# Ternary feed-forward weights by scaling and rounding in place, with the sign pass on ScalarE between the context-output splits

## The chip, the cores and the metric

The kernel runs on one Trainium2 chip, on 8 cores at once, each core with one element of a batch of 8 and with all weights. Nothing is exchanged between cores. The metric is the device time of the slowest core in microseconds (us); a verdict of faster or slower is given from 2% on.

Names of the engines in profile rows: PE is TensorE (matrix products and transposes into the accumulation memory PSUM), PEld its weight load, DVE is VectorE, ACT is ScalarE, POOL is GpSimd, SP is the queue that issues nearly all DMAs. Each engine works through its own instructions in order and waits on semaphores.

## The reference, cut to what matters

A decoder block for x of 512 tokens by 512: self-attention, cross-attention to 64 context rows, and a feed-forward part, each behind a layer norm and added to x. The change touches the weights of the feed-forward part:

```python
def weight_quant(w):
    scale = jnp.clip(jnp.mean(jnp.abs(w)), EPS)
    q = jnp.clip(jnp.round(w / scale), -1.0, 1.0) * scale
    return w + jax.lax.stop_gradient(q - w)
...
gate = h_bitlinear(hidden_states, w_gate)
up = h_bitlinear(hidden_states, w_up)
return h_bitlinear(jax.nn.silu(gate) * up, w_down)
```

So each of the three matrices (512 x 2048) becomes one scale, its mean magnitude, times a matrix of −1, 0 and 1: 0 where the magnitude is under half the scale.

## The kernel before

The program is written engine by engine, in a fixed order by hand; semaphores carry the dependences. Tokens lie in four tiles of 128 rows (index `t`). The stages follow one another: projections and self-attention; the output projection and layer norm; cross attention; the feed-forward part, in which four tiles run as a pipeline.

**The weights.** The three matrices, gate (number 0), up (1) and down (2), are loaded one after another into one buffer, `wst`, in four quarters of 128 x 2048 (`load_ffn`, L259; each quarter waits until the same quarter of the matrix before has been used, by the count of `ternary`). For each quarter ScalarE writes the sign into an 8-bit matrix (`gate_w`, `up_w`, `down_w`; `signs`, L848), then the magnitude over `wst` in place, with the sum of each row on the side (`sums`, L855). When a matrix has its four sums, PE adds them over the partitions with a product by ones (`sum_weights`, L452), VectorE makes the scale and half of it (`thresholds`, L1101), and then for each quarter one pass on VectorE, `ternary` (L1111), compares the magnitude with the half scale and multiplies with the sign.

**Where these passes stand.** Up: ScalarE's sign and magnitude passes stand behind the last exponentials of self-attention, three quarters there and the last one in the middle of the latent queries; VectorE's passes stand behind `latent_low(1)` (two), between `mask_and_centre(0)` and `rotate_queries(1)`, and behind `denominators(1)`. Down: ScalarE's passes stand between the cross-attention exponentials; VectorE's four passes behind `ffn_xt_low(0)`, `ffn_ln(2)` and, two of them, inside the first tile of the feed-forward pipeline.

**Cross attention.** PE makes latent queries of two tiles at a time (`latent_queries(half)`), ScalarE copies them out (`qc`) and VectorE takes the rest that the copy rounds away (`latent_low`, `qc_lo`). Then `rope_queries(half)` (L561) makes eight pairs of heads on PE into four banks of PSUM in turn, and VectorE's `rotate_queries(half)` (L1184) takes each pair with two products, `xc` and `xs` (L1193, L1194), after which PE may use the bank again. `cross_scores(t)` on PE, `mask_and_centre(t)` on VectorE, `cross_exp(t)` on ScalarE, `denominators(t)` on VectorE, the normalisation on GpSimd (L1585), `cross_transposes(t)` on PE, `cross_evacuate(t)` on ScalarE with `cross_low(t)` on VectorE, and `cross_out(t)` on PE follow. Products in two parts need a rounded matrix and its rest: for keys `ak_hi` on ScalarE and `ak_lo` on GpSimd, for the context outputs the eight splits `vp_hi` (L1022) and `vp_lo` (both rests by L1571).

**The feed-forward pipeline.** For each tile, transposes (`xT3`, copied by ScalarE, and its rest `xT3_lo` by VectorE, L1267; rows of the trace call them xT and xT_lo), a Hadamard product (`ffn_rotate`), scales (`ffn_scales`, with `gdiag`, L1263), integers, gate and up products in four groups, `sg` (L1276) on VectorE, the Silu `sgate` on ScalarE (L929), `hid` on VectorE (L1287), three levels of sums and differences shared by VectorE and GpSimd, a second Hadamard product, second integers and the down product. The places of the steps in the first tile are:

```python
if t < NT:
    ffn_silu(t, (0, 1))
...
if t + 1 < NT:
    ffn_intT(t + 1)
if t + 2 < NT:
    ffn_xt(t + 2)
if t < NT:
    ffn_silu(t, (2, 3))
```

(ScalarE, from L1043.) VectorE's part of the same tile, before: `sg` of groups 0 and 1, a `ternary`, `hid` of group 0, `xT_lo`, `sg` of group 2, `hid` of group 1, a `ternary`, `sg` of group 3.

Of the kernel before, what the change touches and what calls it, by code (L numbers as in the profile page):

```python
# [88 lines left out]
def block_kernel(nc, x, seg, ctxT, wq, wk, wv, wo, wkvc, wdq, wuqT, wqr, wuk, wkr2, wkrs2, wuv, wox,  # L89
                 gateT, upT, downT, had, rope_self, rope_cross, krope, iota, ident, out):  # L90
    ctx = ExitStack()
    with ctx:
# [737 lines left out]
        def _(act):  # L830
# [212 lines left out]
            for t in range(NT + 3):  # L1043
                if t < NT:
                    ffn_silu(t, (0, 1))
                if t >= 3:
                    ffn_integers2(t - 3)
                if t + 1 < NT:
                    ffn_intT(t + 1)
                if t + 2 < NT:  # L1050
                    ffn_xt(t + 2)
                if t < NT:
                    ffn_silu(t, (2, 3))
                if t + 2 < NT:
# [621 lines left out]
```

## Time and profile before

| what | us |
|---|---|
| median of the runs shown (2 runs, 356.47 to 357.99) | 357.23 |
| time of the profiled execution | 353.39 |
| span of its slowest core (core 4) | 351.9 |
| spans of the eight cores | 340.5 to 351.9 |

The profiled execution is one of its own; its span runs from the first to the last instruction of the slowest core, and 1.5 us of its time lie around the span. All rows of the trace are of core 4, in us from the span's start. A row of a timeline has the start, the time taken, the engine, the line of the kernel, the operation with its output and inputs, and, in brackets, how long the engine stood idle before it and what ended that.

### The profile page before, as it was taken

The page shows a single profiled execution, that of the slowest core. Times are in us where ns is not written, and L with a number is a line of the kernel's source. Part 1 is how long each engine was busy: PE and PEld are TensorE (multiplying, and loading weights), DVE is VectorE, ACT ScalarE, POOL GpSimd, SP SyncE. Part 2 cuts the span into 40 slices and gives each one's busy share as a digit, 9 for nine tenths or more (in the row PEclk, how much of TensorE's full clock was granted, in tenths as well). Part 3 has the DMA queues.
Part 4 walks back from the last instruction along what each step waited for, and adds up shares of the span by engine and source line. Part 5 has one row for each costly group of instructions (what it writes and reads, how often), then busy time and mean ns, then how long its engine had stood idle before and what let it go on. Part 6 is the DMA issues. An engine that isn't in the chain of part 4 may idle for free.

```text
span 351.9 us, 5066 instructions; the slowest of 8 cores (340.5 to 351.9 us)
## 1 busy us (share of the span) xinstructions
PE 303.2 (86%) x2018; PEld 222.7 (63%) x2018; DVE 266.0 (76%) x354; ACT 162.5 (46%) x198; POOL 144.7 (41%) x106
## 2 busy tenths in 40 slices
PE   6999789978288978879989999998998859778795
PEld 6888778623045322223479989987898758765472
DVE  2588001995169989986456998899989999999952
ACT  1621131214558556849846473663352431525541
POOL 2288211010000638750625992414007387949200
PEclk9899757995678799999999999999999998989989
DMA  7999997999930090303100352300000000000001
GB/s 161 286 248 258 194 216 189 131 262 321 332 108 0 6 326 32 121 1 85 64 2 2 86 175 99 119 2 0 2 1 2 3 2 0 2 2 30 0 30 61
DMA packets 17222, 34.82 MB, mean 99 GB/s; under 512 B 1872, under 2 KB 6480, under 8 KB 15920
## 3 DMA queue, kind: packets, MB, share of 16 engines
q1 hardware_dynamic: 16672, 33.46, 35.4%
q0 software_dynamic: 528, 1.05, 1.1%
q8 instruction: 16, 0.26, 0.3%
q14 instruction: 6, 0.05, 0.1%
HBM read 28.67 MB, written 1.05 MB: 84 GB/s over the span
## 4 chain that ended last, share of the span: by engine, by line
PE 34%; DVE 31%; DMA 13%; issue 9%; SPq 5%; POOL 4%; ACT 3%; ACTq 0%; DVEq 0%; POOLq 0%
DMA wuv_sb<-in_wuv 6%; DMA wst<-in_gateT 5%; SPq L257 5%; PE ps L557 4%; PE ps L559 3%; PE ps L558 3%; DVE negmax L1141 3%; PE ps L476 3%; DVE sg L1276 2%; PE ps L466 2%; DVE hid_b L1299 2%; DVE gmax L1315 2%; PE ps L420 2%; PE ps L549 2%; DVE hid L1287 2%
## 5 line engine op out<-in xcount | busy, mean ns | idle before, releaser
L1141 DVE TENSOR_REDUCE negmax<-ps 128x2 f32<-128x1024 f32 x32 | 36.9, 1217 | 38.9 <-PE ps L476 38.9
L883 ACT ACTIVATE pt<-ps 128x1024 f32<-128x1024 f32 x32 | 31.6, 1022 | 18.8 <-PE ps L494 7.4
L1563 POOL TENSOR_TENSOR psum<-pt,pt 128x1024 f32<-128x1024 f32 x4 | 12.3, 3080 | 49.9 <-ACT pt L883 37.7
L476 PE MATMUL ps<-ks,qs 96*128 96x512 f32 x64 | 23.6, 484 | 1.8 <-DVE negmax L1141 1.8
L668 PE MATMUL ps<-had_sb,hid 128*128 128x128 f32 x128 | 18.8, 307 | 7.4 <-DVE hid L1287 3.4
L494 PE MATMUL ps<-qs,ks 98*128 98x512 f32 x64 | 22.9, 469 | 2.2 <-ACT pt L883 1.5
L494 PEld LDWEIGHTS ps<-qs,ks 98*128 98x128 f32 x64 | 11.1, 204 | 19.7 <-ACT pt L883 16.6
L859 ACT ACTIVATE wst<-wst 128x2048 f32<-128x2048 f32 x12 | 23.0, 1914 | 0.3
L668 PEld LDWEIGHTS ps<-had_sb,hid 128*128 128x128 f32 x128 | 17.2, 215 | 8.8 <-DVE hid L1287 3.8
L653 PE MATMUL ps<-fqT,gate_w 128*128 128x128 bf16 x256 | 17.8, 225 | 4.5 <-DVE sg L1276 4.4
L929 ACT ACTIVATE sgate<-sg 128x512 f32<-128x512 f32 x16 | 10.0, 631 | 24.5 <-DVE sg L1276 24.5
L476 PEld LDWEIGHTS ps<-ks,qs 96*128 96x128 f32 x64 | 12.4, 215 | 14.1 <-DVE negmax L1141 9.5
L653 PEld LDWEIGHTS ps<-fqT,gate_w 128*128 128x128 fp8e4 x256 | 15.7, 101 | 5.9 <-issue 5.8
L447 PE MATMUL ps<-wox_sb,vT 128*64 128x512 f32 x32 | 12.2, 852 | 8.1 <-ACT vp L834 6.0
L1571 POOL TENSOR_TENSOR vp_lo<-vp,vp_hi 128x512 fp32r<-128x512 f32 x8 | 17.1, 2170 | 4.1 <-ACT vp_hi L1022 4.1
L507 PE MATMUL ps<-pt,vw 128*32 128x512 f32 x128 | 17.9, 632 | 0.0
L653 PE MATMUL ps<-fqT,up_w 128*128 128x128 bf16 x256 | 17.8, 225 | 0.0
L1585 POOL TENSOR_TENSOR ex<-ex,xrec 128x1024 f32<-128x1024 f32 x4 | 9.5, 2392 | 18.9 <-DVE xrec L1233 18.9
L1603 POOL TENSOR_TENSOR hid_b<-hid 128x512 f32<-128x512 f32 x8 | 14.3, 1789 | 6.2 <-DVE hid L1287 5.9
L1614 POOL TENSOR_TENSOR hid<-hid_b 128x1024 f32<-128x1024 f32 x4 | 9.4, 2347 | 15.7 <-DVE hid_b L1299 15.7
L653 PEld LDWEIGHTS ps<-fqT,up_w 128*128 128x128 fp8e4 x256 | 15.8, 101 | 0.0
L1180 DVE RECIPROCAL rcp<-ps 128x512 f32<-128x512 f32 x4 | 13.4, 3350 | 2.6 <-PE ps L524 2.6
(191 smaller groups left out, 836.2 us busy)
## 6 DMA issues: line engine op xcount, KB each, us to landing
wox_sb<-in_wox SPq DMA_DIRECT2D x8, 512.0 KB, 13.3
wst<-in_gateT SPq DMA_DIRECT2D x4, 1024.0 KB, 19.2
wst<-in_upT SPq DMA_DIRECT2D x4, 1024.0 KB, 6.9
wst<-in_downT SPq DMA_DIRECT2D x4, 1024.0 KB, 6.0
qs<-parts SPq DMA_DIRECT2D x12, 256.0 KB, 13.1
wuqT_sb<-in_wuqT SPq DMA_DIRECT2D x1, 1536.0 KB, 17.3
ks<-parts SPq DMA_DIRECT2D x6, 256.0 KB, 12.1
xcur<-in_x SPq DMA_DIRECT2D x4, 256.0 KB, 5.7
```

Source lines behind the costliest of these rows:

```text
L257: sp.dma_start(dst, src).then_inc(sems[name], 16)
L476: mm = pe.matmul(ps[:, b0 + u, :], qs[0:96, h + u, t * P:(t + 1) * P], ks[0:96, h // 2, :], start=True, stop=True)
L494: mm = pe.matmul(ps[:, b0 + u, :], ks[0:98, pair, kt * P:(kt + 1) * P], qs[0:98, 2 * pair + u, :], start=True, stop=True)
L507: mm = pe.matmul(ps[HD * strip:HD * (strip + 1), b, :], vw[:, kt, g * HD:(g + 1) * HD], pt[(8 * c + 2 * kt + strip // 2) % 6][:, 512 * (st ...
L557: pe.matmul(to, a, b, start=start, stop=False)
L653: mm = pe.matmul(ps[:, b, u * P:(u + 1) * P], w[:, c, f:f + P], fqT[:, t % 2, c, :], start=c == 0, stop=c == KC - 1)
L668: mm = pe.matmul(ps[:, b, u * P:(u + 1) * P], hid[t % 3][:, 4 * g + u, :], had_sb[:, 0, 0:P].bitcast(F32), start=True, stop=True)
L859: act.activation(wst[:, cols], wst[:, cols], ACT.Abs, accum_out=wabs[:, n, quarter:quarter + 1]).then_inc(sems["wabs"], 1)
L883: act.activation(pt[j % 6][:, :], ps[:, b0:b0 + 2, :].rearrange("p b q -> p (b q)"), ACT.Exp, scale=SELF_SCALE).then_inc(sems["probs"], 1)
L1141: dve.tensor_reduce(negmax[:, t, h:h + 2], ps[:, b0:b0 + 2, :], AX.X, ALU.max, negate=True).then_inc(sems["smax"], 1)
L1571: pool.tensor_tensor(to, whole, hi.bitcast(F32), ALU.subtract).then_inc(sems[name + "_lo"], 1)
L1603: step(pool.tensor_tensor(b[:, :, 0, :], a[:, :, 0, :], a[:, :, 1, :], ALU.add))
```

## The change

For the up and down matrices (the gate matrix stays as it was) the weights are made ternary in another way. ScalarE first takes the magnitudes, with the row sums on the side, and writes them into the 8-bit matrix, where they are only overwritten later; `wst` stays as loaded (`magnitudes`). When the scale is known, VectorE multiplies `wst` in place with the reciprocal of the scale and adds a large constant, MAGIC, which rounds to an integer (`scaled`, a tensor_scalar with one input). ScalarE then writes the sign of `wst` − MAGIC into the 8-bit matrix (`rounded_signs`), and this counts as `ternary`.

The passes are also placed anew: `sum_weights(1)` on PE directly behind `latent_queries(0)`; `thresholds(1)` and the four `scaled(1, ..)` on VectorE ahead of `rotate_queries(0)`; the up signs on ScalarE before every second `vp_hi`; the down magnitudes between the cross exponentials; `thresholds(2)` and two `scaled(2, ..)` around the last `denominators`, the other two near `ffn_xt_low`; the down signs in front of the last `cross_evacuate` calls and in the first feed-forward tile. A small constant is set by GpSimd at the start.

```diff
             latent_queries(0)
+            sum_weights(1)
...
-            sum_weights(1)
...
+            def magnitudes(n, quarter):
+
+                act.wait_ge(sems[f"in_ffn{quarter}"], 16 * (n + 1))
...
+                act.activation(w, wst[:, cols], ACT.Abs, saturate=False, accum_out=wabs[:, n, quarter:quarter + 1]
+                               ).then_inc(sems["wabs"], 1)
+
+            def rounded_signs(n, quarter):
+
+                act.wait_ge(sems["scaled"], 4 * n + quarter - 3)
+                act.wait_ge(sems["wabs"], 4 * n + quarter + 1)
...
+                act.activation(w, wst[:, cols], ACT.Sign, bias=unmagic[:, :], saturate=False).then_inc(sems["ternary"], 1)
...
-            signs_and_sums(1, 0)
-            signs_and_sums(1, 1)
+            magnitudes(1, 0)
+            magnitudes(1, 1)
...
             for p in range(HP):
+                if p % 2 == 0:
+                    rounded_signs(1, p // 2)
                 act.copy(vp_hi[:, p, :], vp[:, p, :]).then_inc(sems["vp_hi"], 1)
...
             cross_exp(3)
+            rounded_signs(2, 0)
             cross_evacuate(2)
+            rounded_signs(2, 1)
             cross_evacuate(3)
...
                     ffn_silu(t, (0, 1))
+                if t == 0:
+                    rounded_signs(2, 2)
...
                     ffn_silu(t, (2, 3))
+                if t == 0:
+                    rounded_signs(2, 3)
...
+            def scaled(n, quarter):
+
+                cols = slice(F * quarter, F * (quarter + 1))
+                dve.wait_ge(sems["wabs"], 4 * n + 4)
+                dve.tensor_scalar(wst[:, cols], wst[:, cols], winv[:, n:n + 1], MAGIC, ALU.mult, ALU.add
+                                  ).then_inc(sems["scaled"], 1)
...
             latent_low(0)
+            thresholds(1)
+            for quarter in range(4):
+                scaled(1, quarter)
             rotate_queries(0)
             latent_low(1)
-            thresholds(1)
-            for quarter in range(2):
-                ternary(1, quarter)
             mask_and_centre(0)
-            ternary(1, 2)
             rotate_queries(1)
...
-            ternary(1, 3)
...
             mask_and_centre(3)
+            thresholds(2)
+            scaled(2, 0)
             denominators(2)
             denominators(3)
+            scaled(2, 1)
             residual2(0)
...
             ffn_ln(1)
+            scaled(2, 2)
             ffn_xt_low(0)
-            thresholds(2)
-            ternary(2, 0)
...
-            ternary(2, 1)
+            scaled(2, 3)
...
-                    if t == 0:
-                        ternary(2, 3)
...
-                    if t == 0:
-                        ternary(2, 2)
```

The order on VectorE around the first rotary pairs, before (`qc_lo` is `latent_low`, `xc` and `xs` are one pair of `rotate_queries`, `up_w` is `ternary(1, ..)`; of the eight pairs the first stands here):

```order
L1201 TENSOR_TENSOR qc_lo_140<-ps,qc_138 96x256 [waits qc]
L1193 TENSOR_TENSOR xc<-ps,ropex_sb 128x256 [waits xr_ps,in_rope_x]
L1194 TENSOR_TENSOR xs<-ps,ropex_sb 128x256
...
L1104 TENSOR_REDUCE wsum<-ps 128x1 [waits wtot_ps]
L1106 TENSOR_SCALAR wsc<-wsum 128x1 [waits wtot]
L1108 TENSOR_SCALAR wthr<-wsc 128x1 [waits dve_step]
L1115 SCALAR_TENSOR_TENSOR up_w<-wst,wthr,up_w 128x2048 [waits dve_step]
L1115 SCALAR_TENSOR_TENSOR up_w<-wst,wthr,up_w 128x2048
```

And in the changed kernel (line numbers are those of its own text):

```order
L1235 TENSOR_TENSOR qc_lo_142<-ps,qc_140 96x256 [waits qc]
L1128 TENSOR_REDUCE wsum<-ps 128x1 [waits wtot_ps]
L1130 TENSOR_SCALAR wsc<-wsum 128x1 [waits wtot]
L1133 RECIPROCAL winv<-wsc 128x1 [waits dve_step]
L1149 TENSOR_SCALAR wst<-wst,winv 128x2048 [waits wabs,dve_step]
L1149 TENSOR_SCALAR wst<-wst,winv 128x2048 [waits wabs] x3
L1227 TENSOR_TENSOR xc<-ps,ropex_sb 128x256 [waits xr_ps,in_rope_x]
L1228 TENSOR_TENSOR xs<-ps,ropex_sb 128x256
```

The scale and the four large passes stood behind all eight pairs and the second `qc_lo`, and now stand ahead of the first pair.

The order on ScalarE in the first feed-forward tile, before (`sgate` is the Silu of a group, `gsc` and `fqT` are `ffn_intT`, `xT` is `ffn_xt`):

```order
L929 ACT_TABLE_LOAD
L929 ACTIVATE sgate<-sg 128x512 [waits sg] x2
L919 COPY gsc<-ps 128x128 [waits fintT_ps]
L920 COPY fqT<-ps 128x512
L838 CAST xT_152<-ps 128x512 [waits xt_ps,had_ps]
L929 ACTIVATE sgate<-sg 128x512 [waits hid,sg] x2
```

And in the changed kernel (`down_w` is `rounded_signs(2, 2)` and `(2, 3)`):

```order
L945 ACT_TABLE_LOAD
L945 ACTIVATE sgate<-sg 128x512 [waits sg] x2
L880 ACTIVATE down_w<-wst,unmagic 128x2048 [waits wabs,scaled]
L935 COPY gsc<-ps 128x128 [waits fintT_ps]
L936 COPY fqT<-ps 128x512
L840 CAST xT_154<-ps 128x512 [waits xt_ps,had_ps]
L945 ACTIVATE sgate<-sg 128x512 [waits hid,sg] x2
L880 ACTIVATE down_w<-wst,unmagic 128x2048 [waits wabs,scaled]
```

One sign pass now stands between the first two Silus and the copies for the next tiles, and one behind the second two.

The order on VectorE at the last two softmax sums, before (`xsum` and `xrec` are `denominators(2)` and `(3)`):

```order
L1226 TENSOR_TENSOR ex<-ex,xmax 128x1024 [waits dve_step]
L1231 TENSOR_REDUCE xsum<-ex 128x16 [waits xexp]
L1233 RECIPROCAL xrec<-xsum 128x16 [waits dve_step]
L1231 TENSOR_REDUCE xsum<-ex 128x16 [waits xexp]
L1233 RECIPROCAL xrec<-xsum 128x16 [waits dve_step]
L1237 TENSOR_TENSOR xcur<-ps,xcur 128x512 [waits xo_ps]
```

And in the changed kernel:

```order
L1260 TENSOR_TENSOR ex<-ex,xmax 128x1024 [waits dve_step]
L1128 TENSOR_REDUCE wsum<-ps 128x1 [waits wtot_ps]
L1130 TENSOR_SCALAR wsc<-wsum 128x1 [waits wtot]
L1133 RECIPROCAL winv<-wsc 128x1 [waits dve_step]
L1149 TENSOR_SCALAR wst<-wst,winv 128x2048 [waits wabs,dve_step]
L1265 TENSOR_REDUCE xsum<-ex 128x16 [waits xexp]
L1267 RECIPROCAL xrec<-xsum 128x16 [waits dve_step]
L1265 TENSOR_REDUCE xsum<-ex 128x16 [waits xexp]
L1267 RECIPROCAL xrec<-xsum 128x16 [waits dve_step]
L1149 TENSOR_SCALAR wst<-wst,winv 128x2048 [waits wabs]
L1271 TENSOR_TENSOR xcur<-ps,xcur 128x512 [waits xo_ps]
```

The down scale and one pass now stand ahead of the two sums, and a second pass ahead of the residual.

## Rows read from the trace of the kernel before

**Rows 1.** The page's busy line: engine, us, share of the span, instructions.

```profile
PE 303.2 (86%) x2018; PEld 222.7 (63%) x2018; DVE 266.0 (76%) x354; ACT 162.5 (46%) x198; POOL 144.7 (41%) x106
```

**Rows 2.** Busy time by stage: us, busy of each engine (x instructions), clock, DMA.

```profile
183.70:238.00 54.30, 53.63 (x371) 49.24 (x372) 48.22 (x67) 32.52 (x36) 29.83 (x14) 1.00 0.26 78
241.00:257.30 16.30, 16.30 (x81) 13.22 (x79) 14.36 (x32) 5.03 (x10) 1.56 (x4) 1.00 0.01 2
271.00:300.00 29.00, 22.26 (x283) 20.77 (x282) 28.90 (x43) 9.20 (x17) 20.07 (x13) 0.94 0.01 1
```

**Rows 3.** VectorE's timeline around rotate_queries(0) and thresholds(1): start, us, operation, idle before.

```profile
183.07 0.42 DVE L1201 TENSOR_TENSOR qc_lo<-ps,qc 96x256 fp32r<-96x256 f32 x1 [0.46 <-ACT qc L1020]
184.76 0.42 DVE L1193 TENSOR_TENSOR xc<-ps,ropex_sb 128x256 f32<-128x256 f32 x1 [1.26 <-PE ps L559]
...
193.53 0.42 DVE L1201 TENSOR_TENSOR qc_lo<-ps,qc 96x256 fp32r<-96x256 f32 x1 [0.45 <-ACT qc L1020]
194.43 6.38 DVE L1115 SCALAR_TENSOR_TENSOR up_w<-wst,wthr,up_w 128x2048 fp8e4<-128x2048 f32 x2
```

**Rows 4.** PE's timeline: the first matmul of rope_queries(0) and of what follows.

```profile
183.71 0.35 PE L557 MATMUL ps<-qc,wqr_hi 96*128 96x256 f32 x1 [0.20 <-issue]
...
189.44 3.66 PE L549 MATMUL ps<-xT,wdq_sb 128*96 128x128 f32 x32
```

**Rows 5.** GpSimd's timeline at 185: both ak_lo subtractions.

```profile
185.19 4.79 POOL L1571 TENSOR_TENSOR ak_lo<-ak,ak_hi 96x1024 fp32r<-96x1024 f32 x2 [4.72 <-ACT ak_hi L1016]
```

**Rows 6.** Single lines of the kernel: count, ns min/median/max, first and last start.

```profile
L1263 DVE TENSOR_SCALAR gdiag<-ident_f,fs x4: 276/762/1267, 250.5 to 284.0; 128x128 f32<-128x128 f32 x4
...
L1338 DVE TENSOR_SCALAR f2q<-fv x2: 694/694/694, 332.6 to 341.7; 128x1024 bf16<-128x1024 f32 x2
...
L1115 DVE SCALAR_TENSOR_TENSOR up_w<-wst,wthr,up_w x4: 2257/3229/3375, 194.4 to 221.7; 128x2048 fp8e4<-128x2048 f32 x4
...
L853 ACT ACTIVATE up_w<-wst x4: 1893/1909/1914, 160.7 to 186.0; 128x2048 fp8e4<-128x2048 f32 x4
```

**Rows 7.** Timelines of VectorE and GpSimd where both want SBUF.

```profile
112.46 6.78 DVE L1115 SCALAR_TENSOR_TENSOR gate_w<-wst,wthr,gate_w 128x2048 fp8e4<-128x2048 f32 x2
...
114.74 2.35 POOL L1563 TENSOR_TENSOR psum<-pt,pt 128x1024 f32<-128x1024 f32 x1 [37.70 <-ACT pt L883]
...
270.70 1.27 DVE L1263 TENSOR_SCALAR gdiag<-ident_f,fs 128x128 f32<-128x128 f32 x1
...
270.62 1.26 POOL L1603 TENSOR_TENSOR hid<-hid_b 128x512 f32<-128x512 f32 x1
```

**Rows 8.** Busy time by stretch, as rows 2, around two of PE's stands.

```profile
88.00:94.10 6.10, 0.13 (x1) 0.00 (x0) 1.67 (x2) 2.47 (x3) 0.00 (x0) 0.78 1.02 335
94.10:101.80 7.70, 6.76 (x17) 2.45 (x18) 2.36 (x2) 3.46 (x6) 0.00 (x0) 0.50 0.66 234
...
288.20:293.40 5.20, 5.16 (x64) 5.19 (x65) 5.20 (x7) 2.42 (x5) 5.04 (x4) 0.67 0.02 3
```

**Rows 9.** Timelines of VectorE, GpSimd and PE around the last two normalisations.

```profile
234.24 1.22 DVE L1231 TENSOR_REDUCE xsum<-ex 128x16 f32<-128x1024 f32 x1
...
235.82 3.77 POOL L1585 TENSOR_TENSOR ex<-ex,xrec 128x1024 f32<-128x1024 f32 x2 [10.15 <-DVE xrec L1233]
...
240.07 1.16 PE L602 MATMUL ps<-ident_f,ex 128*128 128x128 f32 x8 [0.94 <-DVE ptx_lo L1210]
```

**Rows 10.** Timelines of ScalarE and VectorE in the first feed-forward tile.

```profile
261.30 0.63 ACT L929 ACTIVATE sgate<-sg 128x512 f32<-128x512 f32 x1 [0.92 <-DVE sg L1276]
262.45 0.60 ACT L838 CAST xT<-ps 128x512 fp32r<-128x512 f32 x1
...
261.18 2.34 DVE L1115 SCALAR_TENSOR_TENSOR down_w<-wst,wthr,down_w 128x2048 fp8e4<-128x2048 f32 x1
...
264.04 0.68 DVE L1267 TENSOR_TENSOR xT_lo<-ps,xT 128x512 fp32r<-128x512 f32 x1
...
265.83 2.35 DVE L1115 SCALAR_TENSOR_TENSOR down_w<-wst,wthr,down_w 128x2048 fp8e4<-128x2048 f32 x1
```

More of the change, by code:

```diff
@@ L79 @@
 kv_ps kv kr_ps kr kd kT_ps kT vT_ps vT ak_ps ak vo_ps vo
-signs wabs wtot_ps wtot ternary
+signs magic wabs wtot_ps wtot scaled ternary
 smax_ps smax nms nmt_ps nmt st_ps probs low_sum high_sum pv den at wo_ps x1
@@ L152, in block_kernel @@
         wthr = place("wthr", [P, 3], F32)
+        winv = place("winv", [P, 3], F32)
+        unmagic = place("unmagic", [P, 1], F32)
         kvT = place("kvT", [P, LK], F32)
@@ L792, in _ @@
             cross_scores(3)
+            sum_weights(2)
             cross_transposes(1)
@@ L796, in _ @@
             cross_transposes(2)
-            sum_weights(2)
             cross_transposes(3)
@@ L860, in sums @@
                                ).then_inc(sems["wabs"], 1)
-            def signs_and_sums(n, quarter):
-                signs(n, quarter)
-                sums(n, quarter)
+            def magnitudes(n, quarter):
+                act.wait_ge(sems[f"in_ffn{quarter}"], 16 * (n + 1))
+                cols = slice(F * quarter, F * (quarter + 1))
+                w = ternary_w[n][:, :, :].rearrange("p c n -> p (c n)")[:, cols]
+                act.activation(w, wst[:, cols], ACT.Abs, saturate=False, accum_out=wabs[:, n, quarter:quarter + 1]
[3 more added lines that the diff above has]
+                act.wait_ge(sems["wabs"], 4 * n + quarter + 1)
+                if n == 1 and quarter == 0:
+                    act.wait_ge(sems["magic"], 1)
+                cols = slice(F * quarter, F * (quarter + 1))
+                w = ternary_w[n][:, :, :].rearrange("p c n -> p (c n)")[:, cols]
+                act.activation(w, wst[:, cols], ACT.Sign, bias=unmagic[:, :], saturate=False).then_inc(sems["ternary"], 1)
             def values(t):
@@ L1007, in _ @@
                 act.copy(wqr_hi[m][:, :], (wqr0, wqr1)[m][:, :]).then_inc(sems["wqr_hi"], 1)
-            signs_and_sums(1, 2)
+            magnitudes(1, 2)
+            magnitudes(1, 3)
             for half in range(2):
@@ L1021, in _ @@
             for p in range(HP):
+                if p % 2 == 0:
+                    rounded_signs(1, p // 2)
                 act.copy(vp_hi[:, p, :], vp[:, p, :]).then_inc(sems["vp_hi"], 1)
             act.wait_ge(sems["den"], KC)
-            signs_and_sums(2, 0)
+            magnitudes(2, 0)
             cross_exp(0)
-            signs_and_sums(2, 1)
+            magnitudes(2, 1)
             cross_exp(1)
-            signs_and_sums(2, 2)
+            magnitudes(2, 2)
+            magnitudes(2, 3)
             cross_evacuate(0)
@@ L1107, in thresholds @@
                 settle()
-                step(dve.tensor_scalar(wthr[:, n:n + 1], wsc[:, n:n + 1], 0.5, None, ALU.mult))
+                if n:
+                    step(dve.reciprocal(winv[:, n:n + 1], wsc[:, n:n + 1]))
+                else:
+                    step(dve.tensor_scalar(wthr[:, n:n + 1], wsc[:, n:n + 1], 0.5, None, ALU.mult))
                 settle()
@@ L1286, in hidden @@
                     dve.wait_ge(sems["had2_ps"], FG * (t - 2))
+                elif t == 2 and g == 0:
+                    dve.wait_ge(sems["ternary"], 12)
                 dve.tensor_tensor(hid[t % 3][:, 4 * g:4 * g + 4, :].rearrange("p u q -> p (u q)"), sgate[:, n % 2, :],
@@ L1500, in _ @@
             step(pool.memset(mhalf[:, :], -0.5))
+            pool.memset(unmagic[:, :], -MAGIC).then_inc(sems["magic"], 1)
             pool.memset(kd[:, :, :], 0.0).then_inc(sems["kd_zero"], 1)
```

3 lines of the change are left out of this document (1 added, 2 removed).

## Prediction

> **What bounds the kernel now.** Four views, in this order. The busy line of the page comes first: PE 86% and VectorE 76% of the span [rows 1]. It is a mean over stages that have different limits, so the stages come next. From 183.7 to 238 PE is busy 53.63 of 54.3 us, from 241 to 257.3 all 16.3; from 271 to 300 it is VectorE that is busy, 28.90 of 29, while PE stands still for 6.74 [rows 2]. So up to 257.3, cross attention and the first feed-forward steps are paced by PE, and VectorE work taken out there is hidden; after it, each us of VectorE work counts. Six of the eight removed `ternary` calls lie before 257.3, two after it. The third view, VectorE's timeline around `rotate_queries(0)`, shows what the four new `scaled(1, ..)` displace [rows 3, 4]. The fourth, GpSimd beside it, shows who else wants SBUF's ports then [rows 5, 7].
>
> **The passes themselves.** ScalarE has four Sign and four Abs passes of 2048 columns per matrix before, and four Abs and four Sign after: some 1.9 us each [rows 6], none saved, but the Sign half is now due after the threshold. VectorE loses eight `ternary` calls, 2.26 us alone and up to 3.38 us beside GpSimd for the second matrix [rows 6]; it gains eight `scaled`. No row has a tensor_scalar of 2048 columns. 128 columns take 0.276 us undisturbed, 1024 take 0.694 [rows 6], which is 0.47 ns a column, and 2048 come to 0.69 + 0.48 = 1.2 us. Bounds: twice the shorter row's slope leaves no less than 1.1; the other end is the 2.34 us of the call that it replaces, at the same columns [rows 10]. I take 1.2, since the two tensor_scalar rows are the same operation.
>
> **Term 1: VectorE is late for rope_queries(0).** Before, VectorE ends `latent_low(0)` and stands still 1.26 us until PE's first rotary pair is there at 184.76; from then on PE and VectorE walk through the eight pairs together [rows 3]. Now `thresholds(1)` and four `scaled` stand between the two. From the last `qc_lo` to the first large pass `thresholds` took 194.43 − 193.53 = 0.90 us [rows 3], so the first `scaled` starts at 183.07 + 0.90 = 183.97. The four alone need 4.8 us. But GpSimd starts the two `ak_lo` subtractions at 185.19, 2.4 us each [rows 5], and in these rows one of the two engines stands while the other works: a `gdiag` tensor_scalar that takes 0.276 us elsewhere took 1.27, ending as GpSimd's operation of 270.62 ended; and of two `gate_w` calls in a row (6.78 us for 4.7 us of work) the second stood for as long as GpSimd's 2.35 us operation, which got in between them [rows 6, 7]. So both `ak_lo` get in between the `scaled`, and VectorE reaches the first pair at 183.97 + 4.8 + 4.8 = 193.6 in place of 184.8. PE has four banks for the pairs, numbers 0 to 3, and needs (189.44 − 183.71) / 8 = 0.716 us a pair [rows 4]: it does four until 186.6, then waits for VectorE's first `xc` and `xs`, 0.8 us after 193.6. That is a wait from 186.6 to 194.4, 7.8 us, and all that follows on PE to 257.3 is full, so nothing takes it up. Queued behind: the rest of the pairs, `latent_queries(1)`, both context scores; on ScalarE `qc` and the 8 us of sign passes between the splits `vp_hi`, which are not late for `cross_out`. Ends: without any exclusion VectorE arrives at 188.8 and the wait is 3.0; with 2.34 us a call it is 12.4.
>
> The Trainium skill (SBUF — State Buffer, Who interferes with whom) states that a tensor_scalar in the two-port mode and a GpSimd operation take the shared ports one after the other, each for a whole instruction. By that rule the 7.8 us stand and the 3.0 us fall; the `gdiag` rows agree (1.27 for 0.276 us), though no run here shows it yet for 2048 columns.
>
> **Term 2: TensorE's clock.** After PE's stand of 6 us (88 to 94.1) the granted clock read 0.50, 1.2 GHz of 2.4, until 101.8, in which PE did 6.76 us of work: 3.4 lost. After the shorter stands before 288.2 the clock fell for part of 5.2 us (mean 0.67): 1.7 lost [rows 8]. A stand of 7.8 us is nearest to the first; I take 3.0, since that stretch also held 0.9 us of idling. Ends 0 and 3.4.
>
> **Term 3: denominators(2) and the transposes behind them.** In the order, `thresholds(2)` and `scaled(2, 0)`, 0.6 + 1.2 us, now stand ahead of `denominators(2)`. VectorE has lost the 2.26 us of `ternary(1, 3)` [rows 6] shortly before, so GpSimd's third normalisation starts about where it did, at PE's pace. But `scaled(2, 1)` follows `denominators(3)` and falls on this normalisation (1.9 of the 3.77 us of two): it waits for its end, runs 1.2 us and holds the fourth back, and the residual and `cross_low(2)` behind it [rows 9]. Before, the fourth began at once, and PE waited 0.94 us at 240.07. Now this comes 1.2 + 0.2 = 1.4 us later. Ends 0 and 2.5. `scaled(2, 2)` and `(2, 3)` are shorter than the calls they replace; PE is full there [rows 2], gain nothing.
>
> **Term 4: the feed-forward start.** Two `ternary` of 2.3 us leave, at 261.18 and 265.83 [rows 10]: 4.6 us. But the sign pass (1.9 us) now stands ahead of ScalarE's `gsc`, `fqT` and `xT`: from `sgate` at 261.30 to `xT` at 262.45 were 1.15 us, now 3.06, so `xT` starts at 264.36 and ends at 264.95. VectorE's `xT_lo` is next in its queue and runs at 265.0 in place of 264.04: 0.96 later, the first removed call is lost. The second gives back 2.3 − 0.96 = 1.3. VectorE is full to 300 [rows 2], so 1.3 are kept. Ends 0 and 4.6. The second sign pass lies beside VectorE's row maximum; PE's `ffn_down(0)` waits for it far later.
>
> **At nothing.** The sign passes between the splits put GpSimd's eight `vp_lo` some 8 us later; the context scores, which PE runs first and fully busy [rows 2], hide it, and without that cover it would be up to those 8. SP's down loads now wait for these sign passes, and ScalarE reads the loads only behind them in its own queue; nobody else waits on that queue but the output stores. `sum_weights` moves on PE to places where the sums are long there, 0.1 us each.
>
> **Sum.** 7.8 + 3.0 + 1.4 − 1.3 = +10.9 us on the profiled execution: 353.39 to 364.3. The two runs shown have a median of 357.23, 1.1% above that execution; the same sum on it gives 368.1.
>
> **Rivals.** A: VectorE keeps the ports over its four calls in a row, `ak_lo` runs behind them to 193.6, still ahead of PE's scores. For it: where the two engines met before, the pair was of another operation; against it: the `gate_w` rows. Then 3.0 + 0 to 1.7 (clock) + 1.4 − 1.3: +3 to +5, 360 to 362. B, the other side: the feed-forward pays it back. Its place is 261 to 300, its price the whole 4.6 us, and 1.7 more if PE's stands ahead of 288.2 shrink and the clock no longer falls there [rows 8]; it decides if `xT` does not wait for the sign pass and the wait at rope_queries(0) is the 3.0. For it: PE's 6.74 us of idling [rows 2]; against it: ScalarE works in order. Then 3.0 + 1.4 − 6.3: −2, 355. C: `scaled` takes 2.34 us: 4 x 1.1 more in term 1, +15, 372. Against it: the slope of rows 6.
>
> The Trainium skill (VectorE: DVE Perf Modes, The perf-mode tier table) puts an fp32 tensor_scalar of 2048 columns at 1227 ns; by that C falls, and the sum stays.
>
> **How the numbers follow.** Chances: forecast 0.60, A 0.22, B 0.10, C 0.08. A measurement here tells about 2%, 7.1 us, from no change. The forecast's own ends are 7.8 + 1.7 + 0 − 4.6 = +5 and 7.8 + 3.4 + 2.5 = +13.7 (362 to 371); I give 0.54 of its 0.60 to more than 7.1. Slower: 0.54 + 0.08 = 0.62. Within 2%: 0.06 + 0.22 + 0.06 of B = 0.34; faster by more: 0.04, the rest of B, if the waits fall away wholly. The range goes from 358, under A and above B, to 372, C.
>
> **What would show it.** Term 1: PE idle some 8 us in the middle of rope_queries(0), released by VectorE's `xs`; `scaled(1, ..)` spread over nearly 10 us with `ak_lo` in between. Term 2: granted clock 0.50 after it. Term 3: a `scaled` of over 1.5 us beside GpSimd, and a longer wait of the last two transposes. Term 4: `xT_lo` waiting for ScalarE. Wrong: `scaled` in one piece of 4.8 us, PE idle for 3 us or less there, or a feed-forward part shorter by 4 us or more.

## The result and the profile after

The changed kernel takes 363.78 us (median of 11 runs, 359.63 to 365.66); the kernel before, run beside it, 353.16 us (10 runs). The ratio is 1.0297, with a 95% interval of 1.0226 to 1.0369: slower, with 10.6 us between the medians. The ratio leaves out executions that were slower as a whole than the others of the same kernel, and the profiled execution (365.51 us, slowest core 6, span 363.9 us; 1.6% above the fastest) is one of these.

How late a core reaches the first rotary pair differs by some 10 us from core to core in both kernels (174 to 184 us before, 174 to 185 after). So the two are compared from there, by stretches on PE's timeline of each core: from the first product of `rope_queries(0)` to `cross_transposes(2)` (written `transposes(2)` from here on), on to `transposes(3)`, on to the first gate product, on to the end of the span.

| us | before, by core | after, by core | from core 4 before to core 6 after | term, forecast |
|---|---|---|---|---|
| first pair to transposes(2) | 54.3, all cores | 62.9 to 64.5 | +10.26 | 1 and 2: +10.8 |
| to transposes(3) | 2.09, all | 3.31, all | +1.22 | 3: +1.4 |
| to the first gate product | 17.2, all | 17.1 on four cores, 18.4 to 18.7 on four | +1.52 | none |
| to the end | 94.5 on five, 92.9 on three | 92.1 on seven, 90.5 on one | −2.43 | 4: −1.3 |
| sum | 166.5 to 168.2 | 175.5 to 178.7 | +10.57 | +10.9 |

The last column but one compares the slowest cores of two single executions; on the core of the changed kernel that lost least the whole way takes 175.5 us. The two levels of the last stretch, 1.6 us apart in both kernels, go with the granted clock: from 76 to 84 us behind the first gate product it reads 0.79 on core 4 of the kernel before and 1.00 on core 3, and in all profiles of this document it is 1.00 there on the cores with the lower level and below 1.00 on the others. Cores 4 and 6 both have the higher level, so the −2.43 is free of it.

VectorE's and GpSimd's timelines of core 6 after the change, which answer to [rows 3, 5] (start, duration, engine, line, operation; in brackets the idle time before it and who ended it; a row that ends in x4 holds four instructions):

```profile
184.55 0.42 DVE L1235 TENSOR_TENSOR qc_lo<-ps,qc 96x256 fp32r<-96x256 f32 x1 [0.45 <-ACT qc L1036]
...
185.46 9.05 DVE L1149 TENSOR_SCALAR wst<-wst,winv 128x2048 f32<-128x2048 f32 x4
...
194.43 0.41 DVE L1227 TENSOR_TENSOR xc<-ps,ropex_sb 128x256 f32<-128x256 f32 x1
...
186.85 3.29 POOL L1605 TENSOR_TENSOR ak_lo<-ak,ak_hi 96x1024 fp32r<-96x1024 f32 x1 [4.90 <-ACT ak_hi L1033]
...
190.11 3.32 POOL L1605 TENSOR_TENSOR ak_lo<-ak,ak_hi 96x1024 fp32r<-96x1024 f32 x1
...
191.15 3.36 DVE L1149 TENSOR_SCALAR wst<-wst,winv 128x2048 f32<-128x2048 f32 x1
...
244.98 1.28 DVE L1149 TENSOR_SCALAR wst<-wst,winv 128x2048 f32<-128x2048 f32 x1
```

A `scaled` without company takes 1.28 us; the four `scaled(1, ..)` take 8.97 us from the first one's start to the first `xc`. The second starts at 185.46 + 1.20 = 186.66, ahead of GpSimd's first `ak_lo`; from there the engines alternate, and an `ak_lo` that took 2.4 us before takes 3.3, a `scaled` 3.36.

PE's timeline and its windows on the same core, which answer to [rows 2, 4, 8, 9] (in the windows: length; busy us and, behind an x, the number of instructions of PE, of its weight loads, of VectorE, ScalarE and GpSimd; the granted clock; the busy share of the DMA engines and GB/s):

```profile
188.00 0.28 PE L561 MATMUL ps<-qc,wqr_lo 96*128 96x256 f32 x1
195.23 0.58 PE L559 MATMUL ps<-qc,wqr_hi 96*128 96x256 f32 x1 [6.96 <-DVE xs L1228]
...
249.72 1.09 PE L604 MATMUL ps<-ident_f,ex 128*128 128x128 f32 x8 [0.16 <-POOL ex L1619]
253.03 1.62 PE L604 MATMUL ps<-ident_f,ex 128*128 128x128 f32 x8 [2.21 <-DVE ptx_lo L1244]
```

```profile
185.20:188.30 3.10, 3.07 (x24) 2.87 (x24) 3.03 (x5) 2.52 (x4) 1.45 (x1) 1.00 0.00 0
188.30:195.20 6.90, 0.00 (x0) 0.00 (x0) 6.90 (x5) 0.00 (x0) 5.12 (x2) 0.77 0.00 0
195.20:202.30 7.10, 7.07 (x33) 7.07 (x34) 4.89 (x14) 0.00 (x0) 0.00 (x0) 0.50 0.00 0
202.30:249.70 47.40, 47.12 (x315) 42.45 (x313) 32.24 (x47) 28.22 (x31) 16.80 (x12) 1.00 0.28 90
253.00:257.20 4.20, 4.17 (x17) 3.69 (x18) 4.13 (x9) 2.15 (x4) 1.12 (x3) 0.59 0.00 0
```

PE does four pairs, stands 6.96 us until VectorE's `xs` frees a bank, and then works 7.1 us at a granted clock of 0.50. From 202.3 on it is full again. It stands 2.21 us ahead of `transposes(3)`, and on this core the clock falls a second time behind that (0.59).

Behind `transposes(2)`, VectorE and GpSimd:

```profile
248.97 1.78 DVE L1149 TENSOR_SCALAR wst<-wst,winv 128x2048 f32<-128x2048 f32 x1
...
252.21 1.27 DVE L1244 TENSOR_TENSOR ptx_lo<-ps,ptx 128x512 fp32r<-128x512 f32 x2
...
247.76 4.74 POOL L1619 TENSOR_TENSOR ex<-ex,xrec 128x1024 f32<-128x1024 f32 x2 [13.82 <-DVE xrec L1267]
```

And ScalarE, VectorE and GpSimd in the first feed-forward tile, beside [rows 7, 10]:

```profile
276.30 1.99 ACT L880 ACTIVATE down_w<-wst,unmagic 128x2048 fp8e4<-128x2048 f32 x1
...
278.81 0.60 ACT L840 CAST xT<-ps 128x512 fp32r<-128x512 f32 x1
...
279.44 0.69 DVE L1301 TENSOR_TENSOR xT_lo<-ps,xT 128x512 fp32r<-128x512 f32 x1 [3.12 <-ACT xT L840]
...
281.85 0.68 DVE L1324 TENSOR_TENSOR hid<-sgate,ps 128x512 f32<-128x512 f32 x1
...
283.85 0.28 DVE L1297 TENSOR_SCALAR gdiag<-ident_f,fs 128x128 f32<-128x128 f32 x1
284.04 0.68 DVE L1324 TENSOR_TENSOR hid<-sgate,ps 128x512 f32<-128x512 f32 x1
...
282.66 1.27 POOL L1638 TENSOR_TENSOR hid_b<-hid 128x512 f32<-128x512 f32 x1
284.00 1.28 POOL L1637 TENSOR_TENSOR hid<-hid_b 128x512 f32<-128x512 f32 x1
```

`xT` stands behind the sign pass and VectorE behind `xT`. Counted from the first gate product (257.30 us before, 271.77 after, 276.99 on the core of e5_signs that is shown below), VectorE's marks are:

| us from the first gate product | before | after | e5_signs |
|---|---|---|---|
| `xT_lo` | 6.7 | 7.7 | 5.8 |
| third `hidden` | 11.4 | 10.1 | 8.2 |
| `gdiag` starts, and takes | 13.4, 1.27 | 12.1, 0.28 | 11.6, 1.29 |
| fourth `hidden` | 14.6 | 12.3 | 12.9 |
| fifth `hidden` | 19.3 | 16.9 | 16.5 |
| last residual sum | 91.1 | 88.7 | 88.3 |

So after the change VectorE is 0.9 us late at `xT_lo`, 1.3 early behind the second removed `ternary`, 2.3 early behind `gdiag`, and stays so to the end. `gdiag` starts at 283.85, where one GpSimd operation ends (282.66 + 1.27 = 283.93) and the next has not begun (284.00).

### The profile page after: what moved, and what is told of

Its sections match the earlier page's. It is cut to its first block, busy times and chain, and to the rows that moved or that the text cites. A ratio compares the mean times of both kernels' runs of the same rounds, so it can differ in the third digit from the quotient of the medians.

```text
span 363.9 us, 5077 instructions; the slowest of 8 cores (349.6 to 363.9 us)
## 1 busy us (share of the span) xinstructions
PE 303.1 (83%) x2018; PEld 221.4 (61%) x2018; DVE 259.3 (71%) x354; ACT 162.1 (45%) x198; POOL 138.5 (38%) x107
## 3 DMA queue, kind: packets, MB, share of 16 engines
q0 software_dynamic: 528, 1.05, 1.0%
HBM read 28.67 MB, written 1.05 MB: 82 GB/s over the span
## 4 chain that ended last, share of the span: by engine, by line
PE 36%; DVE 32%; DMA 12%; issue 7%; ACT 6%; POOL 5%; SPq 1%; ACTq 0%; DVEq 0%; POOLq 0%
DMA ks<-parts 5%; DMA wst<-in_gateT 4%; DVE wst L1149 3%; PE ps L478 3%; PE ps L496 3%; PE ps L559 3%; PE ps L561 3%; PE ps L560 3%; DVE negmax L1175 3%; DVE sg L1310 2%; DVE hid_b L1336 2%; DVE gmax L1352 2%; PE ps L551 2%; PE ps L509 2%; PE ps L655 2%
## 5 line engine op out<-in xcount | busy, mean ns | idle before, releaser
L1597 POOL TENSOR_TENSOR psum<-pt,pt 128x1024 f32<-128x1024 f32 x4 | 12.3, 3068 | 49.3 <-ACT pt L899 37.9
L496 PEld LDWEIGHTS ps<-qs,ks 98*128 98x128 f32 x64 | 11.9, 217 | 20.5 <-ACT pt L899 17.1
L509 PE MATMUL ps<-pt,vw 128*32 128x512 f32 x128 | 18.7, 659 | 0.0
L449 PE MATMUL ps<-wox_sb,vT 128*64 128x512 f32 x32 | 11.2, 789 | 8.8 <-ACT vp L836 8.8
L1619 POOL TENSOR_TENSOR ex<-ex,xrec 128x1024 f32<-128x1024 f32 x4 | 8.5, 2147 | 24.2 <-DVE xrec L1267 24.2
L1605 POOL TENSOR_TENSOR vp_lo<-vp,vp_hi 128x512 fp32r<-128x512 f32 x8 | 11.1, 1410 | 15.3 <-ACT vp_hi L1040 15.3
L559 PE MATMUL ps<-qc,wqr_hi 96*128 96x256 f32 x32 | 10.4, 326 | 7.0 <-DVE xs L1228 7.0
L1214 DVE RECIPROCAL rcp<-ps 128x512 f32<-128x512 f32 x4 | 13.4, 3350 | 3.2 <-PE ps L526 3.2
L1637 POOL TENSOR_TENSOR hid_b<-hid 128x512 f32<-128x512 f32 x8 | 12.6, 1575 | 7.2 <-DVE hid L1324 6.9
L695 PE MATMUL ps<-down_w,f2qT 128*128 128x512 fp8e4 x64 | 14.6, 379 | 0.7 <-DVE f2qT L1382 0.4
```

The costliest lines, as they stand in the source:

```text
L496: mm = pe.matmul(ps[:, b0 + u, :], ks[0:98, pair, kt * P:(kt + 1) * P], qs[0:98, 2 * pair + u, :], start=True, stop=True)
L509: mm = pe.matmul(ps[HD * strip:HD * (strip + 1), b, :], vw[:, kt, g * HD:(g + 1) * HD], pt[(8 * c + 2 * kt + strip // 2) % 6][:, 512 * (st ...
L559: pe.matmul(to, a, b, start=start, stop=False)
L695: mm = pe.matmul(ps[:, DOWN_BANK[t], :], f2qT[:, k, :], down_w[:, k, :], start=k == 0, stop=k == FC - 1)
L1214: step(dve.reciprocal(rcp[:, :], ps[:, b + 1, :]))
L1597: pool.tensor_tensor(total, first, second, ALU.add).then_inc(sems["low_sum"], 1)
```

## The experiments

Each is the changed kernel with one edit, unless it says otherwise; the diffs are shortened to the calls that move. The ratio is to the kernel before, timed beside it; e1 to e4 shared a chip, e5 to e7 another (on which the kernel before took 356.13 us), e9 and e10 a third. The stretches are those of the table above, each from one profiled execution. e1_move and e10_move are the same kernel on two chips, so a ratio is good to no more than the 0.6% between theirs.

| us | first pair to transposes(2) | to (3) | to gate | to end | ratio, 95% interval |
|---|---|---|---|---|---|
| before | 54.3 | 2.09 | 17.2 | 94.5 or 92.9 | 1 |
| after | 62.9 to 64.5 | 3.31 | 17.1 or 18.4 to 18.7 | 92.1 or 90.5 | 1.0297 (1.0226 to 1.0369) |
| e1_move | 54.3 | 3.31 | 17.1 or 18.7 | 92.1 or 90.5 | 0.9944 (0.9886 to 1.0002) |
| e10_move (the same) | 54.3 to 55.1 | 3.31 | 17.1 or 18.4 to 18.6 | 92.2 | 1.0008 (0.9961 to 1.0054) |
| e2_ak | 58.7, 59.6, 60.2 | 3.31 | 17.1 or 18.5 to 18.7 | 92.2 | 1.0109 (1.0022 to 1.0195) |
| e3_clock | 61.35 | 3.31 | 18.5 to 18.8 | 92.1 | 1.0204 (1.0111 to 1.0297) |
| e4_third | 63.0 to 64.6 | 2.15 | 18.3 | 92.1 or 90.5 | 1.0199 (1.0087 to 1.0311) |
| e5_signs | 63.0 to 64.5 | 3.31 | 17.1 or 18.6 to 18.7 | 91.8 or 90.1 | 1.030, medians only |
| e6_all | 54.3 | 2.15 | 17.7 | 91.8 or 90.1 | 0.9973 (0.9926 to 1.0021) |
| e7_two | 54.8 | 3.31 | 17.1 or 18.6 to 18.8 | 92.2 or 90.6 | 1.004, medians only |
| e9_late | 54.3, one core 55.3 | 2.15 | 17.3 | 91.7 or 90.1 | 0.9931 (0.9895 to 0.9967) |

**The place of the calls (terms 1 and 2).** e1_move:

```diff
 # VectorE
 latent_low(0)
-thresholds(1); scaled(1, 0..3)
 rotate_queries(0)
 latent_low(1)
+thresholds(1); scaled(1, 0..3)
 mask_and_centre(0)
 # PE: sum_weights(1) from behind latent_queries(0) to behind latent_queries(1)
```

> The changed kernel with one thing undone: thresholds(1) and the four scaled(1, ..) stand behind rotate_queries(0) and latent_low(1) on VectorE, and sum_weights(1) behind latent_queries(1) on PE. Theory (terms 1 and 2: VectorE is late for rope_queries(0), and the clock falls in the stand): PE no longer stands at the fifth pair, the granted clock stays at 1.00 from 185 to 240, PE's stretch from the first rotary pair to the transposes(2) goes back from about 64 us to 54 us, and the ratio to the kernel before goes from 1.030 to about 1.000 (0.993 to 1.006), what is left being term 3 (+1.4) and the feed-forward (-2.4). Rival (the sign passes in ScalarE's queue and the late down loads are what costs, wherever the scaled stand): the stretch stays over 60 us and the ratio over 1.015.

The stretch is 54.3 us on all eight cores: terms 1 and 2 are gone, and nothing else of the change costs anything there, though the four sign passes still stand between the splits `vp_hi`. The ratio is in the range expected (0.9944, and 1.0008 in e10_move), and the rival falls. At their new place the four calls take 4.87 us and PE does not wait for them (core 2, VectorE's timeline; VectorE, not PE, waits next):

```profile
193.51 4.87 DVE L1149 TENSOR_SCALAR wst<-wst,winv 128x2048 f32<-128x2048 f32 x4
198.80 1.23 DVE L1255 TENSOR_TENSOR ex<-ps,maskt 128x1024 f32<-128x1024 f32 x1 [0.41 <-PE ps L593]
```

Ahead of `transposes(3)` PE still stands, and behind it the clock still falls on five cores, as on core 0 here (windows):

```profile
232.00:234.00 2.00, 0.00 (x0) 0.00 (x0) 1.93 (x5) 2.00 (x3) 1.92 (x3) 1.00 0.00 0
234.00:236.00 2.00, 1.87 (x13) 1.75 (x13) 1.97 (x4) 1.66 (x3) 0.45 (x1) 0.77 0.00 0
236.00:238.00 2.00, 2.00 (x7) 1.61 (x6) 1.97 (x5) 0.59 (x1) 0.78 (x2) 0.50 0.00 0
```

**GpSimd in between.** e2_ak:

```diff
 # GpSimd
+pool.wait_ge(sems["scaled"], 4)
 for m in range(2):
     low_parts(m, ...)   # ak_lo
```

> The changed kernel, with GpSimd's two ak_lo waiting for the fourth scaled(1, ..). Theory (the two engines take the shared ports one after the other, and GpSimd's two instructions got in between): the four scaled end 5.2 us after the first one's start in place of 8.97, the first xc comes 3.8 us earlier, PE's wait at the fifth pair goes from 6.96 to about 3.2 us; ak_lo is still ahead of the context scores; ratio 1.015 to 1.020. Rival (a scaled at that place takes 2.2 us by itself, for instance because of transfers into SBUF): 8.97 us as before, ratio 1.030. If the clock falls as deep after a stand of 3.2 us as after 7, the gain is 3.8 us; if it does not fall, it is 6 to 7 us (ratio 1.011).

Core 7, VectorE, GpSimd and PE:

```profile
183.39 4.87 DVE L1149 TENSOR_SCALAR wst<-wst,winv 128x2048 f32<-128x2048 f32 x4
...
188.34 4.73 POOL L1605 TENSOR_TENSOR ak_lo<-ak,ak_hi 96x1024 fp32r<-96x1024 f32 x2 [8.46 <-DVE wst L1149]
...
188.98 0.39 PE L559 MATMUL ps<-qc,wqr_hi 96*128 96x256 f32 x1 [2.77 <-DVE xs L1228]
```

Without GpSimd in between, the four take 4.8 us to the first `xc` in place of 8.97, and PE stands 2.77 us in place of 6.96: 4.2 us of the stand are the two `ak_lo`. The rival falls. The stand was 0.4 us shorter than expected, and the ratio lies under the 1.015 to 1.020 expected, into which its interval reaches. The clock fell here too (0.76 from 189 to 196 on core 7): 58.7 − 54.3 is 4.4 us, of which the stand is 2.8 and the clock the other 1.6 to 1.7.

The Trainium skill (SBUF — State Buffer, Who interferes with whom) gives the shared port pair to whoever issued first, for a whole instruction, and blocks the other; this pair of runs agrees, 8.97 us against 4.8.

**The clock alone.** e3_clock:

```diff
 # PE, rope_queries(half), at the fifth pair of half 0
+if m == 4:
+    warm_up(27, 5)
 take(b)
```

> The changed kernel, with 27 matrix products of constants (128 columns each, some 6 us) into PSUM bank 5 between the fourth and the fifth rotary pair, so that PE works through most of its stand. Theory (term 2: the stand lowers the granted clock, and this costs 3 us of its own): granted clock 1.00 after 194, the four later pairs at 0.12 us a product in place of 0.21, and 3 us less: ratio 1.021. Rival (what is slow after the stand is not the clock, or the clock would be low without the stand too): clock 0.50 as before, ratio 1.030.

The stand stays, but PE works through it (core 3, PE's timeline and its window behind the stand; each of the 27 products has two rows in the trace):

```profile
183.06 6.19 PE L373 MATMUL ps<-ones 128*128 128x128 f32 x54
...
190.21 0.39 PE L560 MATMUL ps<-qc,wqr_hi 96*128 96x256 f32 x1 [0.95 <-DVE xs L1231]
```

```profile
189.30:196.00 6.70, 5.79 (x50) 5.80 (x51) 5.49 (x17) 0.02 (x1) 0.00 (x0) 1.00 0.01 2
```

The clock reads 1.00 and the stretch is 61.35 us on every core. So the stand itself costs 61.35 − 54.3 = 7.1 us, and the clock that falls in it 1.5 to 3.2 us more, by core: 3.2 on core 6. So products whose result nobody uses gained 1.5 to 3.2 us in this stretch; the ratio, 1.0204 for 1.0297, points the same way, but the two intervals overlap.

**Half the calls.** e7_two: two `scaled(1, ..)` ahead of `rotate_queries(0)`, two behind `latent_low(1)`.

> The changed kernel with half the dose: thresholds(1) and only two scaled(1, ..) ahead of rotate_queries(0), the other two behind latent_low(1). Theory (the price is a stand of PE from the point where its four banks are full, not a price per call): the two run in 2.5 us before GpSimd's ak_lo gets the ports, the first xc comes 3.4 us after qc_lo in place of 9.9, PE stands for under 1 us at the fifth pair and its clock stays at 1.00; nearly the whole of terms 1 and 2 is gone with half the calls: ratio 0.993 to 1.003. Rival (the cost is proportional to the calls that stand there): half of it stays, ratio 1.012 to 1.016.

PE on core 4:

```profile
190.50 0.39 PE L559 MATMUL ps<-qc,wqr_hi 96*128 96x256 f32 x1 [0.39 <-DVE xs L1228]
```

The stretch is 54.8 us: half the calls cost 0.5 us, where all four cost 8.6 to 10.3. The ratio of medians, 1.004, has no interval; the stretch decides, and the rival falls.

**Term 3.** e4_third:

```diff
 # VectorE
 denominators(3)
-scaled(2, 1)
 residual2(0); ffn_stats(0); cross_low(2)
+scaled(2, 1)
 ffn_ln(0)
 # ScalarE
-rounded_signs(2, 1)
 cross_evacuate(3)
+rounded_signs(2, 1)
```

> The changed kernel, with scaled(2, 1) moved from behind denominators(3) to behind cross_low(2), and its sign pass behind cross_evacuate(3). Theory (term 3: scaled(2, 1) holds up the residual, cross_low(2) and so the transposes(3)): PE's wait at transposes(3) goes from 2.2 us to about 0.9, as before the change, and where the clock fell behind it, it stays at 1.00: 1.4 us on every core and up to 3.7 on cores 3 to 6; ratio 1.019 to 1.026. Rival (GpSimd's third and fourth normalisations set that wait): the wait stays 2.2 us and the ratio 1.030.

PE on core 4:

```profile
248.60 1.16 PE L604 MATMUL ps<-ident_f,ex 128*128 128x128 f32 x8 [1.05 <-DVE ptx_lo L1244]
250.76 0.65 PE L363 MATMUL ps<-ident_f,xn 128*128 128x128 f32 x4 [0.99 <-DVE xn L1106]
```

The wait at `transposes(3)` shrank by 1.16 us (1.3 expected) and came back at once as a wait of 0.99 us for `xn`, since `scaled(2, 1)` now stood ahead of `ffn_ln(0)`: to the gate it is 18.3 us on every core, at a clock of 1.00 on all eight. From `transposes(2)` to the gate that makes 20.5 us, as on the cores of the changed kernel whose clock had not fallen (20.4), and 1.2 to 1.6 less than on the four where it had (21.7 to 22.1). So the theory holds for the wait and missed the 1.4 us on every core: only the second fall of the clock was saved. The ratio lies in the range expected, but its interval overlaps that of the changed kernel.

**Term 4.** e5_signs:

```diff
 # VectorE: scaled(2, 3) from behind ffn_ln(2) to behind ffn_xt_low(0)
 # ScalarE
 ffn_xt(0)
+rounded_signs(2, 2); rounded_signs(2, 3)
 ffn_xt(1)
 ... in the tile loop, at t == 0:
-rounded_signs(2, 2)
-rounded_signs(2, 3)
```

> The changed kernel, with scaled(2, 3) moved up behind ffn_xt_low(0) on VectorE and the last two sign passes moved up between ffn_xt(0) and ffn_xt(1) on ScalarE, where it stands idle for 8 us. Theory (term 4: the sign pass ahead of xT on ScalarE makes xT_lo late and takes back part of what the two removed ternary give): xT_lo of t = 2 no longer waits 3.1 us for ScalarE, and from the first gate product to the end it takes 2.2 us less (89.9 in place of 92.1, or 88.3 in place of 90.5), so that 4.6 us in all are kept: ratio 1.023. Rival (the start of the feed-forward is paced by PE or by the clock, and the removed calls gave all they could): 92.1 as before, ratio 1.030.

Core 2, VectorE's timeline with one row of GpSimd's, and windows from 4 us behind the first gate product on:

```profile
282.78 0.69 DVE L1299 TENSOR_TENSOR xT_lo<-ps,xT 128x512 fp32r<-128x512 f32 x1 [1.23 <-ACT xT L840]
...
287.22 0.69 DVE L1282 TENSOR_REDUCE fs<-ps 128x1 f32<-128x512 f32 x1 [1.36 <-PE ps L629]
...
288.64 1.29 DVE L1295 TENSOR_SCALAR gdiag<-ident_f,fs 128x128 f32<-128x128 f32 x1
...
288.58 1.27 POOL L1636 TENSOR_TENSOR hid<-hid_b 128x512 f32<-128x512 f32 x1
```

```profile
280.99:284.99 4.00, 4.00 (x72) 3.99 (x70) 2.77 (x5) 2.38 (x5) 0.25 (x1) 1.00 0.01 4
284.99:290.99 6.00, 6.00 (x81) 5.43 (x79) 4.54 (x11) 1.95 (x3) 5.84 (x5) 1.00 0.00 0
290.99:296.99 6.00, 6.00 (x81) 5.49 (x78) 6.00 (x10) 2.99 (x6) 1.45 (x2) 1.00 0.02 4
```

The theory missed. `xT_lo` comes 1.9 us earlier, as it should, but VectorE then waits 1.36 us for PE, which is busy all the 16 us of these windows, and `gdiag` takes 1.29 us again, beside GpSimd; to the end it is 91.8 in place of 92.1 us. The rival holds in the main: with the `ternary` and the sign pass out of the way, the next in line is PE, and behind it the `gdiag` that meets GpSimd.

**All moves together.** e6_all and e9_late have the `scaled(1, ..)` where e1_move has them, and move the other calls from their places in the changed kernel to here:

```diff
 # VectorE, behind denominators(3): no scaled(2, 1)
 cross_low(3); ffn_ln(1)
+scaled(2, 1)
 ffn_xt_low(0)
+scaled(2, 2)
+scaled(2, 3)            # e6_all; e9_late leaves it behind ffn_ln(2)
 residual2(2); ffn_stats(2); ffn_scales(0)
 # ScalarE
 ffn_xt(0)
+rounded_signs(2, 1); rounded_signs(2, 2)
 ffn_xt(1); ffn_round(0); ffn_intT(0)
+rounded_signs(2, 3)
```

> All three moves in one: the scaled(1, ..) behind rotate_queries(0) and latent_low(1); scaled(2, 1) behind ffn_ln(1), not ahead of ffn_ln(0) as in e4_third; scaled(2, 2) and (2, 3) behind ffn_xt_low(0); the sign passes (2, 1) and (2, 2) between ffn_xt(0) and ffn_xt(1), (2, 3) behind ffn_intT(0). Theory: against e1_move (0.994) the wait ahead of transposes(3) goes back to 0.9 us and is not made up for by a wait for ffn_ln(0), 1.2 us; the clock does not fall behind it, 1.5 us on most cores; and the feed-forward gives 2.2 us: 4 to 5 us, ratio 0.980 to 0.985. Rival (VectorE is full from the third normalisation to the gate, so that a moved call is only late elsewhere, as in e4_third): ratio 0.988 to 0.994.

> As e6_all, with scaled(2, 3) left behind ffn_ln(2), where VectorE waits for PE anyway, so that residual2(2) and ffn_scales(0) are not behind it; the last sign pass behind ffn_intT(0) as in e6_all. Theory (in e6_all scaled(2, 3) made ffn_scales(0) late): from transposes(3) to the first gate product 17.1 to 17.2 us in place of 17.74, from the first rotary pair to the end 165.4 or 163.8 us (before: 168.2 or 166.5), ratio to the kernel before 0.988 to 0.994. Rival (something else holds the gate back by 0.6 us): 17.7 us, ratio as e6_all.

> The kernel of e1_move once more, beside e9_late on one chip. Theory: from the first rotary pair to the end 166.9 or 168.5 us, the latter on the cores whose clock falls behind the wait ahead of transposes(3), which is 2.2 us here and 0.9 to 1.05 in e9_late: 1.5 to 3 us longer than e9_late on the slowest core. Rival (the falls of the clock there are not tied to that wait): e9_late shows them on some cores too.

VectorE in e6_all (core 5), then in e9_late (core 0):

```profile
250.30 2.47 DVE L1147 TENSOR_SCALAR wst<-wst,winv 128x2048 f32<-128x2048 f32 x2
252.69 0.68 DVE L1269 TENSOR_TENSOR xcur<-ps,xcur 128x512 f32<-128x512 f32 x1
...
254.23 0.66 DVE L1282 TENSOR_REDUCE fs<-ps 128x1 f32<-128x512 f32 x1
```

```profile
250.24 0.69 DVE L1269 TENSOR_TENSOR xcur<-ps,xcur 128x512 f32<-128x512 f32 x1
...
252.12 0.69 DVE L1282 TENSOR_REDUCE fs<-ps 128x1 f32<-128x512 f32 x1 [0.25 <-PE ps L629]
```

e6_all missed its expectation (0.980 to 0.985): the feed-forward gave only e5's 0.3 us more than the changed kernel's, and 0.6 us were lost ahead of the gate, since two `scaled` in a row made the residual and `ffn_scales(0)` late. By the stretches it is still some 1 to 2.5 us shorter than e1_move on cores of the same last level; the ratios do not show it. In e9_late `ffn_scales(0)` waits for PE again, and the part to the gate is 17.3 us (expected 17.1 to 17.2). It is the only version with an interval below 1: 350.60 us against 353.35, ratio 0.9931, which is less than the 2% from which a verdict is given. e10_move beside it took 353.74 us; its clock fell ahead of the gate on four cores, e9_late's on none, so the rival of e10_move falls. Part of the distance is the level of the last stretch, 92.1 us on all cores of e10_move and 90.1 on seven of e9_late; why the clock there fell less often is not shown. The 55.1 and 55.3 us on one core each go with a granted clock of 0.81 at the start of that stretch.

## Why the prediction held, and where its steps missed

The forecast was 368.1 us, 3.0% over the median shown; the ratio measured is 2.97% over, and its interval lies above 1.02. In us the forecast lies 4.3 above the 363.78 measured, since the two runs it stood on (357.23) were slower than the ten timed beside the change (353.16). By steps:

**Term 1** (VectorE late for `rope_queries(0)`): the mechanism stands, shown by e1 and e2. Its size was 7.8 us; the stand is 6.96, 7.1 in the stretch. The four calls took 8.97 us in place of 9.6, since the two `ak_lo` cost 4.2 us and not 4.8, and PE's first four pairs took 3.1 us in place of 2.9. Of the prediction's bounds for a call, the 1.1 us comes out as twice the row of 1024 columns less that of 128, and not from a slope; the 1.28 measured lies within them. Rival A (VectorE keeps the ports) falls by the alternation above and by e2. Rival C (2.34 us a call) falls: 1.28 us. The Trainium skill (VectorE: DVE Perf Modes, The perf-mode tier table) has 1227 ns for such a call; the row of 1.28 us agrees.

**Term 2** (clock, 3.0 us): shown by e3; 3.2 us on the slowest core, 3.1 on another, 1.5 to 2.2 on the other six. So 3.0 fits the slowest core and not the kernel as a whole. The stand is the same on all cores; what the clock takes behind it is not.

**Term 3** (+1.4 us): 1.22 us. `scaled(2, 1)` waited only 0.5 us for GpSimd (1.78 for 1.28 us); the rest is that it stands ahead of the residual and `cross_low(2)` in VectorE's queue. The term left out that the clock could fall behind this wait too: 1.5 us on half the cores, the slowest among them. Moving the call did not by itself give the time back: ahead of `ffn_ln(0)` it gave nothing on the cores whose clock had not fallen (e4, 18.3 us to the gate); behind `ffn_ln(1)`, in e9, most of it was kept (17.3).

**Term 4** (−1.3 us): −2.4 us. The step as worked out came true: `xT_lo` 0.93 us later (0.96), 1.3 us won behind the second `ternary`. What the working lacked is 1.0 us more at the `gdiag` behind it: before, GpSimd's operation fell on it and it took 1.27 us [rows 7]; now VectorE comes at another time and it takes 0.28. It takes 0.28 on all eight cores of the changed kernel and 1.26 to 1.27 on all eight before. That is luck of position, as e5 shows, where it takes 1.29 to 1.31 again. Rival B had the place right, but its price, 4.6 us, is not to be had there: e5 took most of the wait for the sign pass away (1.23 us left of 3.12) and found PE next.

**At nothing:** right for the sign passes between the splits and the later down loads, by e1 (54.3 us to `transposes(2)` with both, 54.3 in the kernel before).

So the sum came out close, 10.57 for 10.9, partly by luck: two things that the prediction didn't have, the second fall of the clock (+1.5) and the `gdiag` without company (−1.0), go against each other.

## What to carry to other kernels

In this kernel, work put ahead of PE's consumer on VectorE cost next to nothing until PE had filled its free banks, and from there its whole length and more: two calls cost 0.5 us, four without GpSimd in between 4.4 to 6.0, four with it 8.6 to 10.3, because the last two then also met GpSimd at the ports, and because the clock fell in PE's stand. Work taken from the busiest engine paid only until the next engine was full (e5), and it shifted which operations meet at the ports, a microsecond either way. In a stretch that is full, a moved call turns up as the next wait, so look at what is queued behind its new place.

## What the runs showed of the hardware

After the same stand (6.87 to 6.97 us) the low clock, 0.50, cost 1.5 us on some cores and 3.2 on others of the same execution; after one of 2.77 us (e2_ak) 1.6 to 1.7 us on six cores, 2.6 and 3.2 on the other two. Behind the wait of some 2.2 us ahead of `transposes(3)` the clock fell on 4 of 8 cores in the changed kernel, 5 in e1_move, 8 in e3_clock, and on 38 of 56 over the seven profiles that have this wait; with 1.05 us there (e4_third, e6_all, e9_late) on none of 24. What decides between the cores stays open.
